# A transformer block with delta-rule attention and eight experts on one core: table loads only on a change, the front of a block one round earlier, four-deep rings, another order

### What does this kernel compute?

```
# layer 0: modulated layernorm, then gated delta rule, 16 heads of 8
h = layernorm(x) * (1 + scale) + shift
q, k, v = silu(conv4(silu(h @ W + b)));  q, k = l2norm(q), l2norm(k)
a, beta = sigmoid(h @ Wa), sigmoid(h @ Wb)
S = a*S - a*beta * (S k) k^T + beta * v k^T;  o = q^T S       # 256 steps
x = x + gate * (o @ Wo + bo)
# then a mixture of 8 experts, hidden width 512, every expert computed, top 2 kept
logits = silu(h @ rw1 + rb1) @ rw2 + rb2;  w = softmax(top2(logits))
x = x + gate * (h + sum_e w_e * (silu(h @ we1_e) @ we2_e + be2_e))
# layer 1: conv, then a chunked state-space scan (chunks of 64) and a projection
x = x + gate * (ssd(silu(conv(h @ Win)), exp-decays(h @ Wdec)) @ Wout)
# then an FFN whose two butterflies of 9 stages are folded into dense matrices
x = x + gate * (gelu(h @ Wx + b) @ Wc + b2)
```

### What does the change do?

A ScalarE table is loaded only where the set wanted differs from the one held. The front of a window (layernorm, projections, first taps) is computed at r+3 instead of r+2, its convolution, norms, keys and solve one round before its chunks. The replicated keys and solved keys lie in two halves of 32 tokens each with semaphores of their own; queries and values are double; A9 has four tiles for two, H four for three. The projected tile p, the convolution and the gates lie by halves of 32 tokens. All engines' lists are reordered to suit, the route softmax moves to the end of the round before, and the expert weights are loaded by ScalarE's queue.

```diff
-        krep = sb("krep", P, DH, COLS)
-        wrep = sb("wrep", P, DH, COLS)
+        krep = [sb(f"krep{i}", P, DH, HC) for i in range(2)]
+        wrep = [sb(f"wrep{i}", P, DH, HC) for i in range(2)]
+        NA = 4
-        A9 = [sb(f"A9{i}", P, NB * DH, CH + 1) for i in range(2)]
+        A9 = [sb(f"A9{i}", P, NB * DH, CH + 1) for i in range(NA)]
-        NH_ = 3
+        NH_ = 4
...
-            sp.dma_start(we1s[:, :, :], we1).then_inc(s_we1_in, 16)
-            sp.dma_start(we2s[:, :, :, :], we2).then_inc(s_we2_in, 16)
...
+                for i, h in enumerate(halves(w)):
+                    if h > 1:
+                        sp.wait_ge(s_outer_done, CPH * (h - 1))
+                    for d in range(DH):
+                        sp.dma_start(krep[h % 2][d::DH, :, :], scratch[w, 0, :, i * HC:(i + 1) * HC].rearrange(
+                            "(h e) n -> h e n", e=DH)).then_inc(s_krep_in[h % 2], 16)
...
@@ block.scalar @@
+            held = [None]
+            def table(kind):
+                if held[0] != kind:
+                    held[0] = kind
+                    if kind == LN_EXP:
+                        nc.scalar.preload_act_table_set(LN_EXP)
+                    else:
+                        nc.scalar.preload_act_table(kind)
...
             def hidden(w, e, k):
-                nc.scalar.preload_act_table(ACT.Silu)
+                table(ACT.Silu)
...
-                if g - 1 > 0:
-                    act.wait_ge(s_scan_done, g - 1)
+                if g - NA + 1 > 0:
+                    act.wait_ge(s_scan_done, g - NA + 1)
...
+                o, n, m_ = r + 1, r + 2, r + 3
+                for s in range(4 * EXPERTS):
+                    e, q = s // 4, s % 4
+                    if s == 0 and o < W:
+                        for i in range(4):
+                            decays(o, i)
+                    if r < W:
+                        hidden(r, e, q)
+                        if s == 2:
+                            gate_rows(r)
+                        if s == 3:
+                            router_bias(r)
+                    if n < W:
+                        if s == 4:
+                            convolved(n)
+                        if s == 6:
+                            norms(n)
+                    if v is not None:
+                        if s == 7:
+                            ln_square(("ssd", v))
+                        if s == 8:
+                            ln_scale(("ssd", v))
+                            modulate(("ssd", v))
...
+                    if m_ < W:
+                        if s == 16:
+                            ln_square(("front", m_))
...
@@ block.vector, the rounds @@
                 if r > 0:
                     mix_expert(r - 1, EXPERTS - 2)
-                if r < W:
-                    route(r)
+                if n < W:
+                    convolve(n)
                 if r > 0:
                     mix_expert(r - 1, EXPERTS - 1)
                     experts_branch(r - 1)
-                if o < W:
-                    solve(o)
-                for e in range(1, EXPERTS):
...
+                for k in range(4):
+                    for i in range(k * step, (k + 1) * step):
+                        chunk(o, i)
+                    if r < W:
+                        mix_expert(r, k)
+                    if v is not None:
+                        if k == 0:
+                            ssd_halo(v)
+                            ln(("ssd", v))
+                        if k == 1:
+                            ssd_decay(v)
+                        if k == 3:
+                            ssd_mix(v)
+                    if k == 2 and n < W:
+                        couple(n, 0)
+                        couple(n, 1)
+                if m_ < W:
+                    carry_hf(m_)
+                    ln(("front", m_))
+                    carry(m_)
+                if n < W:
+                    couple(n, 2)
+                    couple(n, 3)
+                if r < W:
+                    mix_expert(r, 4)
+                if v is not None:
+                    ssd_norm(v)
+                if o < W:
+                    ln(("moe", o))
+                if n < W:
+                    solve(n)
+                if v is not None:
+                    ssd_branch(v)
+                if r < W:
+                    mix_expert(r, 5)
+                if v is not None:
+                    ln(("ffn", v))
+                if o < W:
+                    route(o)
```

### Where does the old version spend its time?

One profiled execution on the slowest core, in us unless ns is written; L12 is line 12 of the kernel. 1 busy time (PEld: TensorE's weight loads), 2 busy tenths in 40 slices (PEclk: granted clock), 3 DMA queues, 4 the chain that ended last, 5 costly groups with the idle time before them and its releaser, 6 DMA issues.

```text
span 889.3 us, 6571 instructions
## 1 busy us (share of the span) xinstructions
PE 523.9 (59%) x2064; PEld 344.0 (39%) x2064; DVE 373.8 (42%) x720; ACT 571.4 (64%) x778; POOL 173.7 (20%) x192
## 2 busy tenths in 40 slices
PE   5667475746406455832683656932658697878524
PEld 4556353524304333421452333521435355545201
DVE  1376355402458701157489111257792021611160
ACT  4862788849418774922894747822776879987334
POOL 0422302350111534012016050112031011000201
PEclk9877777767856987775797678975888889998657
DMA  8651110040130004031000040022000000000000
GB/s 266 261 160 41 53 54 1 1 106 0 36 71 1 1 0 106 1 76 31 1 0 1 0 106 1 1 68 50 0 1 1 0 12 1 1 1 0 12 0 13
DMA packets 22034, 34.13 MB, mean 38 GB/s; under 512 B 12008, under 2 KB 16624, under 8 KB 20976
## 3 DMA queue, kind: packets, MB, share of 16 engines
q1 hardware_dynamic: 22000, 33.72, 13.7%
HBM read 30.56 MB, written 3.15 MB: 38 GB/s over the span
## 4 chain that ended last, share of the span: by engine, by line
ACT 30%; PE 27%; DVE 24%; issue 11%; POOL 4%; DMA 2%; SPq 1%; POOLq 0%; DVEq 0%; ACTq 0%
ACT L1029 9%; PE psS L715 5%; PE psF L699 5%; ACT hid L1033 4%; DVE norm L1294 3%; DVE work L1297 3%; DVE R L1315 3%; ACT hS L896 2%; PE psM L748 2%; DVE zb L1265 2%; DVE H L1326 2%; DVE pbuf L1312 2%; DVE D L1319 2%; DVE D L1313 2%; PE psM L755 2%
## 5 line engine op out<-in xcount | busy, mean ns | idle before, releaser
L699 PE MATMUL psF<-h,we1s 128*128 128x512 f32 (+1 forms) x320 | 165.8, 611 | 87.7 <-ACT hid L1033 87.6
L1029 ACT ACT_TABLE_LOAD x160 | 205.3, 1283 | 2.8
L715 PEld LDWEIGHTS psS<-we2s,hid 128*128 128x128 f32 x1024 | 155.3, 221 | 82.7 <-issue 48.3
L715 PE MATMUL psS<-we2s,hid 128*128 128x128 f32 x1024 | 158.9, 306 | 15.8 <-ACT hid L1033 13.3
L1033 ACT ACTIVATE hid<-psF,col 128x512 f32<-128x512 f32 (+1 forms) x160 | 96.3, 602 | 69.7 <-PE psF L699 68.0
L699 PEld LDWEIGHTS psF<-h,we1s 128*128 128x128 f32 x320 | 64.5, 229 | 137.8 <-ACT hid L1033 101.1
L1632 POOL TENSOR_TENSOR QS<-H,work 128x512 f32<-128x512 f32 x32 | 46.9, 1470 | 279.9 <-DVE H L1326 195.7
L973 ACT ACTIVATE A<-ag 128x512 f32<-128x512 f32 x32 | 18.9, 621 | 95.8 <-DVE H L1326 95.8
L1339 DVE SCALAR_TENSOR_TENSOR acc<-psS,gate,acc 128x128 f32<-128x128 f32 x128 | 36.5, 342 | 85.6 <-PE psS L715 85.4
L553 PE MATMUL psB<-sq,C 128*128 128x512 f32 (+3 forms) x36 | 24.9, 784 | 69.2 <-ACT sq L875 69.2
L1326 DVE TENSOR_TENSOR_SCAN H<-A,D 128x576 f32<-128x576 f32 x32 | 44.3, 1385 | 22.9 <-ACT A L973 17.4
(11 more groups left out here) (197 smaller groups left out, 826.8 us busy)
## 6 DMA issues: line engine op xcount, KB each, us to landing
krep<-scratch_dram SPq DMA_DIRECT2D x24, 256.0 KB, 5.7
wrep<-scratch_dram SPq DMA_DIRECT2D x24, 256.0 KB, 5.7
hid<-fold_mats_dram SPq DMA_DIRECT2D x22, 256.0 KB, 6.1
we1s<-we_dram SPq DMA_DIRECT2D x1, 2048.0 KB, 10.8
we2s<-we_dram SPq DMA_DIRECT2D x1, 2048.0 KB, 15.3
krep<-scratch_dram SPq DMA_DIRECT2D x16, 128.0 KB, 2.8
wrep<-scratch_dram SPq DMA_DIRECT2D x16, 128.0 KB, 2.8
scratch_dram<-work SPq DMA_DIRECT2D x6, 256.0 KB, 2.0
```

Source lines behind the costliest of these rows:

```text
L699: mm(bank[name][:, 0:ncols(w)], we1s[:, e, k * P:(k + 1) * P], h2[w % 2][:, 0:ncols(w)], start=True, stop=True).then_inc(s_hid_mm, 1)
L715: last = mm(bank[name][:, t * P:(t + 1) * P], hid[n % 2][:, k, t * P:(t + 1) * P], we2s[:, e, k, :], start=(k == 0), stop=(k == HT - 1))
L1029: nc.scalar.preload_act_table(ACT.Silu)
```

### How fast was the old version?

| | |
|---|---|
| Time, median of 3 | 889.08 us (888.29 to 891.16) |
| Profiled execution | 891.07 us, span 889.3 us, mean granted TensorE clock 0.781 |
| TensorE matmul busy | 523.9 us (59%) |
| VectorE busy | 373.8 us (42%) |
| ScalarE busy | 571.4 us (64%) |
| GpSimd busy | 173.7 us (20%) |
| Chain that ended last, by engine | ScalarE 30%, TensorE 27%, VectorE 24%, issue 11%, GpSimd 4%, DMA 2% |
| the same by line | table loads of L1029 9%, second product L715 5%, first product L699 5%, SiLU L1033 4%, convolution L1265 2% |
| Route softmax loads (one a round) | from 106.0 to 725.4 us |

### What was expected?

The prediction saw no single engine as the bound, but short waits between ScalarE (busiest), TensorE and VectorE; 889 - 55 - 40 - 40 - 30 + 20 + 15 = 759 us, range 700 to 825.

### What happened to the run time?

The edit saved 17.7% of the run time.

The changed kernel takes 732.2 us (731.14 to 732.68, 4 runs), the kernel before 890.05 us (888.29 to 891.16, 4 runs): a ratio of 0.8226, 95% interval 0.8208 to 0.8245, or 158 us less.

The account below looks back on a forecast made before the run.

Parts of the forecast that it names:

- The loads: ScalarE in the expert loop: about 115 table loads, 148 us of ScalarE, go; 50 to 60 us less time.
- The ring of four decay tiles: ScalarE's waits for scans, 95.8 us with two tiles: with four, decays run ahead of the scans, 35 to 45 us less.
- The spread hidden: VectorE's gap of 13.8 us after the solve: hidden in three or four rounds, 40 us less.
- Convolution and front a round earlier: Round's end: convolution (18 us of the chain) and norms no longer stand in front of the keys, 30 us less.
- The prologue: Before the first round: it takes the front of a third block, 20 us more.
- Overlap: Sum of the terms: waits overlap, so perhaps 10 to 20 us are counted twice; 15 us added back.
- The other side: VectorE's queue: late spread or key product stops the expert loop, 30 us more in five rounds, about 900 us; slower 0.03.

### Why it came out faster, and which steps of the prediction held

The forecast was 759 us with a range of 700 to 825 us; the measured 732.2 us lies in it. The kernel before takes 890 us.

**The main cause.** The largest piece of the 158 us that was measured by itself is that the solve of a window's keys stands at the end of the round before its chunks. Before, at the start of a round with a 64-token window, VectorE waited for TensorE's transposes, solved for 11 us, and then stood 14 us while the solved keys went to DRAM and came back replicated; every chunk, and through the chunks the attention, the router and the next round, waited behind it. Moving this one call in the kernel whose table loads had already been cut took it from 841.9 to 774.2 us, 68 us; putting it back in the changed kernel, with GpSimd's decay products behind layer 1's residuals, cost 58 us (790.5). In round 2 of the first pair the first chunk came 22.4 us sooner behind the experts' branch (the step that turns the experts' sum back for the residual), and the round was 20.9 us shorter. The table loads are the second piece: loading only on a change of set gave 49 us in the old order and 43.5 in the new. Behind loads and early solve 42 us are left for all else that changed, and how they divide is open.

**The loads: held, a little high.** The forecast counted 115 loads of the expert loop, 148 us of ScalarE, and 50 to 60 us of time, since TensorE would be next in a step. The traces show 147 fewer loads (218 to 71) and 189 us; the load cut alone gave 49 us. In the kernel before, each of the 160 loads ahead of the experts' SiLU took 1283 ns, also where ScalarE still held the same table from the SiLU before. The reason given is seen: a step costs TensorE 1.75 us against 1.97 us on ScalarE with a load, and with the loads gone ScalarE waits 166 us for the first product (68 before). But these 0.22 us for each of the 144 loads that the cut alone removed would be an estimated 32 us, and 49 came back, so part of the gain lies outside such steps, where no run tells it apart. The loads stood with 82 us in the chain of the kernel before; 49 came back. The Trainium skill, "ScalarE: Activation LUTs", section "What ACT_TABLE_LOAD costs", states 1283 ns for a load and about 1380 ns of drain for a switch of set. The trace agrees on the load, 1283 ns; of the drain it shows nothing: in the kernel before a SiLU ends at 432.92 us, a load that does switch the set starts at 432.93 us, and the next activation starts at 434.22 us. Here the measurement decides.

**The ring of four decay tiles: wrong.** The forecast took 35 to 45 us for it, from ScalarE's 95.8 us of waiting for scans. In the old order, with the loads cut, four tiles each for the decays and the scans' results took 837.7 us against 841.9 without, 4 us; in the new order two decay tiles for four, the decays in their old places, took 729.7 us against 732.2. That wait was a consequence: the scans were late, because the chunks stood behind solve and spread. With the solve early and the ring still short it fell from 100.9 to 34.9 us by itself. The step that failed is reading a wait's length as the price of the buffer named in it.

**The spread hidden: right mechanism, too small.** The forecast took 40 us for the gap between the solve and the first chunk, the gaps alone (the chain of the kernel before has 10.1, 13.9, 13.8 and 7.8 us). The early solve measured 68 us put in and 58 us taken out, since the solve itself left the path too and now fills idle time: in the kernel with the loads cut the move took VectorE's waits ahead of the chunks from 55.3 to 19.7 us and its waits for the router's logits from 27.3 to 11.4 us.

**Convolution and front a round earlier: not priced apart.** The forecast took 30 us for the convolution and norms that no longer stand in front of the keys, less 20 for the prologue. From the kernel with the loads cut and the early solve (774.2 us) to the changed one (732.2) 42 us are left for all the rest: the earlier front, the halves of the replicated keys, the deeper rings, the expert weights on ScalarE's queue and the other moves. By stages this is 84 us less in the rounds, 37 more in the prologue and 5 more in the tail. The chains fit the reading that short trips between engines went: the key products' matmuls have 20 us of the chain in the kernel with loads cut and early solve and 3 us in the changed one, the projections 21 and 10 us. Ahead of the chunks VectorE still waits 19.7 us in the first of the two kernels and 0.5 us in the second, and 14 of the 84 us fall in the last round of experts (88.2 to 74.0 us), which has neither chunks nor a front; so the earlier front is not the whole of it. No run changed this piece alone, so how the 84 us divide is open, and whether the forecast's 30 us were right is not shown.

**The prologue: undersized.** Forecast 20 us more, measured 33. The chain of the changed kernel has one gap of 30 us there, in which GpSimd holds window 0's state reads behind the third window's gates. That gap was not the price: with the third window's projections put behind window 0's output the kernel took 727.9 us, 4 less. The folding of the butterfly matrices ends at 100.6 us on TensorE, for 80.7 us before, as it now stands behind the second window's key products and ScalarE's norms in those engines' lists; that reading is argued from the timelines and was not tried.

**Overlap.** The forecast took off 15 us for double counting. The load cut alone (49 us) and everything but the load cut (115 us) add to 164 us for the 158 of both, so they overlap by 6. The total came within 27 us because errors cancelled, which is luck: the ring was priced at 40 us and gave at most 4, and the loads gave 6 less than the 55 taken, while the solve gave 68 us for 40 (with the loads cut first), and behind it the rest took 84 us out of the rounds, for 30 forecast, and put 42 into prologue and tail, for 20.

**The other side.** The rival that the forecast named, 900 us from late spreads that stop the expert loop behind chunks set first in VectorE's list, did not come: ahead of the first product of the chunks VectorE waits 0.5 us in all in the changed kernel, 56.7 us before.

### What carries over to other kernels?

When a result must make a round trip through memory before its use, look at what the producing engine does just before it: if it is idle there, moving the producer ahead of that wait can hide the producer and the trip together, here by one moved call. A long wait for a buffer may say that its reader is late, and not that the buffer is too small; ask what holds the reader first, and price the ring by a run. And a cost cut on the busiest engine can return far less than the busy time removed where the next engine is close behind, here 49 us for 185, about a quarter.

### What was not expected of the hardware?

TensorE's busy time fell with the same 2064 matmuls, from 523.9 to 495.0 us, while its mean granted clock rose from 0.781 to 0.822. The stretches of rounds 1 to 4 (us, busy and count by engine, granted clock, DMA share, GB/s), before:

```profile
215.30:361.80 146.50, 71.26 (x273) 47.49 (x273) 67.31 (x114) 91.51 (x122) 38.66 (x36) 0.74 0.14 33
361.80:562.50 200.70, 116.25 (x421) 70.84 (x420) 91.53 (x163) 121.81 (x161) 41.35 (x39) 0.78 0.10 24
562.50:722.70 160.20, 96.64 (x413) 62.45 (x413) 79.33 (x145) 101.94 (x133) 23.17 (x17) 0.80 0.08 17
722.70:819.30 96.60, 77.00 (x351) 50.60 (x351) 29.24 (x81) 87.15 (x107) 3.57 (x3) 0.91 0.01 3
```

and after:

```profile
221.50:323.30 101.80, 63.55 (x272) 45.91 (x272) 72.96 (x112) 52.68 (x96) 38.39 (x35) 0.83 0.15 44
323.30:463.90 140.60, 102.11 (x414) 64.46 (x414) 86.34 (x167) 75.81 (x115) 30.97 (x31) 0.84 0.16 47
463.90:581.20 117.30, 93.94 (x404) 61.21 (x405) 68.01 (x130) 64.51 (x102) 19.75 (x17) 0.88 0.01 3
581.20:655.20 74.00, 66.34 (x341) 44.85 (x340) 24.75 (x59) 46.37 (x72) 4.74 (x4) 0.98 0.02 4
```

In round 1 the clock rose from 0.74 to 0.83 and TensorE's busy time fell from 71.3 to 63.6 us; in round 4 it rose from 0.91 to 0.98 and the busy time fell from 77.0 to 66.3 us, with 341 matmuls for 351.

The clock is not the whole account, though. With the table loads cut and nothing else changed, the busy time was already 493.3 us at a mean granted clock of 0.794, and in round 1 it was 67.5 us at the same 0.74 as before. With all but the load cut changed it was 501.3 us, at a mean clock of 0.832, above that of the changed kernel, though TensorE was busy for a smaller share of the span (65% for 68%). So a higher clock and fewer gaps stand side by side in these two traces, but neither follows the other from run to run, and what shortened the matmuls, whose ends the profile models, is open.
